# Two layers of cross-attention: a written order of steps for each engine, and another owner for parts of the exponentials and the row norm

## What was changed

ORDER and its delays give way to one table of steps for each engine and slot. Steps have new names there: A takes products out of PSUM, D is ScalarE's part of the root, R GpSimd's, G and F centre and scale one half of the rows, N0 to N5 are the parts of the normalisation, B adds the output bias, H0 and H1 load half a stack of keys and queries, E spreads the products, L loads the residual, W stores the result. All rounded high halves of the exponentials are now written by ScalarE, with a second exponential, and all low halves by GpSimd. The root's multiplications go from VectorE to GpSimd. The stack loads wait for matmuls in place of VectorE's low halves, and those of pair 0 and the spread of products have a wait more.

```diff
-ORDER = [steps.split() for steps in (
-    "X0 Y9 M1 X1 Y10 X2 Y11 S0 X3 Y0 S1 V0 X4 Y1 S2 V1 X5 Y2 S3 K0 X6 Y3 M0 K1 S4 X7 Y4 Q S5 T0 X8 Y5 V2 S6 X9 Y6 S7 X10 Y7 X11 Y8 T1",
-    "Y9 V0 M1 X0 X1 Y10 S0 Y11 V1 X2 S1 X3 Y0 X4 Y1 S2 K0 X5 Y2 S3 K1 X6 M0 Y3 Q S4 X7 Y4 V2 X8 S5 Y5 X9 X10 S6 Y6 Y7 X11 Y8 S7",
-    "Y9 V0 M1 X0 X1 Y10 S0 Y11 V1 X2 S1 X3 Y0 X4 Y1 S2 K0 X5 Y2 S3 K1 X6 M0 Y3 Q S4 X7 Y4 V2 X8 S5 Y5 X9 X10 S6 Y6 Y7 X11 Y8 S7",
-    "V0 X0 Y9 M1 X1 Y10 V1 S0 X2 Y11 V2 S1 X3 Y0 S2 K0 X4 Y1 S3 K1 X5 Y2 M0 Q X6 Y3 S4 O0 X7 Y4 S5 X8 Y5 O1 S6 X9 Y6 X10 Y7 X11 Y8 S7")]
...
-SPLIT_AT = [(4, 5, 9, 11), (8, 10, 11), (9, 10, 11), (6, 8, 10)]
-NORM_AT = (5, 6, 7, 8, 9, 10)
...
-DVE_DELAY = {'X': 2, 'K': 3, 'Q': 2, 'V': 2}
-ACT_DELAY = {'K': 0, 'Q': 0, 'V': 0}
-DVE_LO = (2, 6, 11)
-ACT_HI = (1, 3, 4, 5, 6, 7, 8, 9, 11)
-LN_AT = (0, 0)
...
+PE_STEPS = table(
+    "M1 X0 Y9 X1 X2 Y10 Y11 S0 X3 Y0 X4 S1 Y1 X5 V0 V1 S2 K0 Y2 S3 X6 X7 K1 M0 Y3 X8 S4 Q Y4 Y5 T0 S5 V2 S6 X9 X10 Y6 Y7 S7 X11 T1 Y8",
+    "V0 X0 M1 Y9 X1 Y10 V1 X2 S0 X3 Y11 S1 Y0 X4 Y1 X5 S2 K0 S3 Y2 K1 Y3 X6 X7 Y4 M0 Q S4 V2 X8 X9 Y5 S5 Y6 X10 Y7 S6 X11 Y8 S7",
+    "V0 M1 X0 X1 Y9 Y10 Y11 S0 V1 X2 S1 X3 K0 S2 X4 Y0 Y1 X5 K1 S3 X6 Y2 X7 Y3 M0 Q S4 V2 X8 Y4 S5 Y5 X9 X10 S6 Y6 Y7 X11 Y8 S7",
+    "V0 X0 Y9 M1 V1 Y10 X1 S0 X2 V2 S1 Y11 Y0 X3 X4 S2 K0 S3 K1 Y1 M0 X5 X6 Y2 Q S4 X7 X8 Y3 O0 Y4 O1 S5 Y5 X9 Y6 S6 Y7 X10 S7 Y8 X11")
+ACT_STEPS = table(
+    "X0 D M1 X1 X2 A1 X3 V0 X4 V1 P0 X5 P1 K0 X6 M0 K1 X7 Q X8 V2 T0 X9 A0 P2 X10 X11 P3 T1",
+    "V0 X0 M1 X1 X2 X3 X4 V1 A1 K0 X5 K1 X6 M0 Q X7 X8 V2 X9 P0 P1 X10 X11 P2 P3 A0",
+    "M1 X0 X1 A1 V0 V1 X2 X3 X4 K0 X5 K1 P0 M0 X6 Q X7 V2 X8 A0 X9 X10 P1 P2 P3 X11",
+    "V0 M1 X0 X1 V1 X2 V2 X3 A1 K0 X4 K1 M0 X5 X6 P0 P1 Q X7 X8 P2 X9 X10 A0 P3 X11")
+DVE_STEPS = table(
+    "S0 G0 S1 G1 V0 S2 F0 V1 N0 N1 N2 S3 N3 K0 P0 K1 F1 S4 Q P1 S5 N4 S6 N5 S7 P2 V2 P3",
+    "S0 V0 S1 V1 S2 S3 K0 K1 N0 N1 N2 N3 Q N4 S4 N5 S5 P0 S6 P1 S7 P2 P3 V2",
+    "S0 V0 V1 S1 N0 N1 S2 K0 S3 N2 K1 N3 N4 Q S4 S5 S6 P0 S7 V2 P1 P2 N5 P3",
+    "V0 S0 S1 V1 S2 V2 K0 S3 N0 K1 N1 N2 P0 S4 Q N3 O0 P1 N4 S5 N5 S6 P2 S7 O1 P3")
+POOL_STEPS = table(
+    "P0 X0 X1 R X2 X3 X4 X5 P1 X6 X7 X8 X9 X10 P2 X11 P3",
+    "X0 X1 P0 X2 X3 X4 X5 X6 X7 X8 P1 X9 X10 P2 X11 P3",
+    "X0 X1 X2 X3 P0 X4 X5 X6 X7 X8 X9 X10 P1 X11 P2 P3",
+    "B0 X0 X1 B1 X2 X3 X4 X5 X6 P0 X7 P1 X8 X9 P2 X10 P3 X11")
+SP_STEPS = table(
+    "P0 H1 P1 E P2 H0 P3 T0 W T1",
+    "H1 P0 E P1 H0 P2 P3",
+    "H1 E P0 P1 P2 L H0 P3",
+    "P0 H1 E P1 P2 P3 H0")
...
-                if HI_ON_ACT[c]:
-                    wait(act, pv_done, v * PAIRS + (c - 3))
-                    nc.scalar.activation(e_hi[:, c % 4, :], src, ACT.Exp, scale=SCALE).then_inc(e_hi_act, 1)
-
-                hi_ready(act, v, c - 3)
+                wait(act, pv_done, v * PAIRS + (c - 3))
+                nc.scalar.activation(e_hi[:, c % 4, :], src, ACT.Exp, scale=SCALE).then_inc(e_hi_act, 1)
+
                 lo_ready(act, v, c - 3)
                 nc.scalar.activation(e_ring[0:KEYS, c % 3, :], src, ACT.Exp, scale=SCALE).then_inc(exp_done, 1)
...
-            def halves(v, c):
-
-                ring, at = e_ring[0:KEYS, c % 3, :], c % 4
-                if not (HI_ON_ACT[c] and not LO_ON_DVE[c]):
-                    dve.wait_ge(exp_done, v * PAIRS + (c + 1))
-                    wait(dve, pv_done, v * PAIRS + (c - 3))
-                if not HI_ON_ACT[c]:
-                    nc.vector.tensor_copy(e_hi[:, at, :], ring).then_inc(e_hi_dve, 1)
-                if LO_ON_DVE[c]:
-                    hi_ready(dve, v, c)
-                    nc.vector.tensor_tensor(e_lo[:, at, :], ring, f32(e_hi[:, at, :]), ALU.subtract).then_inc(e_lo_dve, 1)
-
...
-            def layer_norm(i, part):
-
-
-                step = i * LN_STEPS - 2 * LN_STEPS
-                r = [rstd[0:QH, n, :] for n in range(6)]
-                if part == 0:
-                    dve.wait_ge(ln_step, step + 4)
-                    for t in range(2):
-                        nc.vector.scalar_tensor_tensor(out=y_sb[0:QH, t, :], in0=y_sb[0:QH, t, :], scalar=moments[0:QH, t, 0:1],
-                                                       in1=rows[0:QH, 1, :], op0=ALU.subtract, op1=ALU.mult).then_inc(normed, 1)
-                    nc.vector.tensor_scalar(r[2], moments[0:QH, :, 1], LN_EPS, None, ALU.add).then_inc(ln_step, 1)
-                elif part == 1:
-                    dve.wait_ge(ln_act, i * 2 - 2)
-                    nc.vector.tensor_tensor(r[3], r[1], r[1], ALU.mult).then_inc(ln_step, 1)
-                    dve.wait_ge(ln_step, step + 6)
-                    nc.vector.tensor_tensor(r[4], r[3], r[2], ALU.mult).then_inc(ln_step, 1)
-                elif part == 2:
-                    dve.wait_ge(ln_step, step + 7)
-                    nc.vector.tensor_scalar(r[5], r[4], -0.5, 1.5, ALU.mult, ALU.add).then_inc(ln_step, 1)
-                    dve.wait_ge(ln_step, step + 8)
-                    nc.vector.tensor_tensor(r[0], r[1], r[5], ALU.mult).then_inc(ln_step, 1)
-                else:
-                    dve.wait_ge(ln_step, step + 9)
-                    dve.wait_ge(normed, i * 2 - 2)
-                    for t in range(2):
-                        nc.vector.scalar_tensor_tensor(out=y_sb[0:QH, t, :], in0=y_sb[0:QH, t, :], scalar=rstd[0:QH, 0, t:t + 1],
-                                                       in1=rows[0:QH, 2, :], op0=ALU.mult, op1=ALU.add).then_inc(out_ready, 1)
+                nc.vector.bn_aggr(moments[0:QH, t, :], stats[0:QH, t:t + 1, :]).then_inc(moments_done, 1)
+
+            def centre(i, t):
+
+                dve.wait_ge(moments_done, i * 2 - 3 + t)
+                nc.vector.scalar_tensor_tensor(out=y_sb[0:QH, t, :], in0=y_sb[0:QH, t, :], scalar=moments[0:QH, t, 0:1],
+                                               in1=rows[0:QH, 1, :], op0=ALU.subtract, op1=ALU.mult).then_inc(normed, 1)
+
+            def finish(i, t):
+
+                dve.wait_ge(newton, i * NEWTON_STEPS - NEWTON_STEPS)
+                dve.wait_ge(normed, i * 2 - 3 + t)
+                nc.vector.scalar_tensor_tensor(out=y_sb[0:QH, t, :], in0=y_sb[0:QH, t, :], scalar=rstd[0:QH, 0, t:t + 1],
+                                               in1=rows[0:QH, 2, :], op0=ALU.mult, op1=ALU.add).then_inc(out_ready, 1)
 
...
+            def reciprocal_root(i):
+
+                done = i * NEWTON_STEPS - 2 * NEWTON_STEPS
+                r = [rstd[0:QH, n, :] for n in range(6)]
+                pool.wait_ge(moments_done, i * 2 - 2)
+                pool.sem_inc(stats_seen_pool, 1)
+                nc.gpsimd.tensor_scalar(r[2], moments[0:QH, :, 1], LN_EPS, None, ALU.add).then_inc(newton, 1)
+                pool.wait_ge(ln_act, i * 2 - 2)
+                nc.gpsimd.tensor_tensor(r[3], r[1], r[1], ALU.mult).then_inc(newton, 1)
+                pool.wait_ge(newton, done + 2)
+                nc.gpsimd.tensor_tensor(r[4], r[3], r[2], ALU.mult).then_inc(newton, 1)
+                pool.wait_ge(newton, done + 3)
+                pool.sem_inc(stats_seen_pool, 1)
+                nc.gpsimd.tensor_scalar(r[5], r[4], -0.5, 1.5, ALU.mult, ALU.add).then_inc(newton, 1)
+                pool.wait_ge(newton, done + 4)
+                nc.gpsimd.tensor_tensor(r[0], r[1], r[5], ALU.mult).then_inc(newton, 1)
 
...
+                        elif step == "H1":
+
+                            if it.exists(g, 3):
+                                sp.wait_ge(shifted_ready, shifted[g])
+                            load_stack((g + 1) % 2, 1)
+                        elif step == "H0":
+
+                            if it.exists(g, 2):
+                                sp.wait_ge(shifted_ready, half_shifted[g])
+                                sp.sem_inc(copies_free, 1)
+                            sp.wait_ge(proj_taken[staged[g][0]], taken[g])
+                            load_stack(g % 2, 0)
+                        elif kind == "E":
+
+                            if (it.lo, g) != (0, 3):
+                                sp.wait_ge(norm_step, quotients_done[g])
+                                sp.sem_inc(copies_free, 1)
+                            sp.wait_ge(pv_taken, pv_count[g])
+                            for part in range(2):
+                                src = pv_sb[part * DK:(part + 1) * DK, :, :].rearrange("d a (b q) -> d (a b) q", b=2)
+                                sp.dma_start(pv_wide[:, part, :], src).then_inc(wide_loaded, 16)
+                            for j in range(GROUP):
+                                one = pv_sb[2 * DK:2 * DK + 1, :, :]
+                                src = bass.AP(one.tensor, one.offset + j * SQ, [[2 * PAIR, 1], [0, DK], [1, SQ]])
+                                sp.dma_start(pv_wide[j:P:GROUP, 2, :], src).then_inc(wide_loaded, 16)
...
```

More of the change, by code:

```diff
@@ L32, with table @@
 LN_EPS = 1e-5
-ORDER = [steps.split() for steps in (
[4 rows of a table removed]
-LAG = 3
-SPLIT_AT = [(4, 5, 9, 11), (8, 10, 11), (9, 10, 11), (6, 8, 10)]
-NORM_AT = (5, 6, 7, 8, 9, 10)
```

(184 more changed lines are left out.)

66 lines of the change are left out of this document (20 added, 46 removed).

## The program it belongs to

```python
Q = query @ Wq.T + bq; K = key_value @ Wk.T + bk; V = key_value @ Wv.T + bv   # split in 16 heads
attn = softmax(Q @ K.T / sqrt(32))
x = (attn @ V) @ Wo.T + bo + query
return (x - mean(x)) / sqrt(var(x) + 1e-5) * gamma + beta
```

## Where the time went without the edit

| what | value |
|---|---|
| time, median of 3 | 1770.46 us |
| profiled execution, span | 1760.9 us |
| mean granted TensorE clock | 0.933 of full speed |
| TensorE busy | 1554.2 us (88%) |
| VectorE busy | 1281.5 us (73%) |
| ScalarE busy | 1019.2 us (58%); one exponential of a pair 0.54 us |
| GpSimd busy | 876.0 us (50%) |

### Profiler output for the unedited kernel

The page is one execution under the profiler, slowest core; times in us unless marked ns, Lnnn a source line. Parts: engine busy times, 40 slices in busy tenths (PEclk is TensorE's granted clock), DMA queues, the critical chain, the costliest instruction groups (busy, mean ns, idle before and its releaser), DMA issues.

```text
span 1760.9 us, 36469 instructions
## 1 busy us (share of the span) xinstructions
PE 1554.2 (88%) x10944; PEld 1456.4 (83%) x10944; DVE 1281.5 (73%) x1968; ACT 1019.2 (58%) x2161; POOL 876.0 (50%) x681
## 2 busy tenths in 40 slices
PE   5789899898998989898879898999989898998983
PEld 5789799797988979788778887988989897997973
DVE  3577867777676777866757778778778777778774
ACT  3566566565665656555556565665656566565652
POOL 3355545454454544545445455554455456455543
PEclk8889999898999989999889899999989899999987
DMA  5456656474755746647366565655757466575642
GB/s 148 105 92 115 124 87 118 94 114 81 115 100 93 112 82 109 122 92 133 76 129 102 121 112 91 106 109 86 113 100 113 79 105 118 83 114 100 94 57 37
DMA packets 127918, 179.59 MB, mean 102 GB/s; under 512 B 30128, under 2 KB 83504, under 8 KB 127792
## 3 DMA queue, kind: packets, MB, share of 16 engines
q1 hardware_dynamic: 127792, 178.18, 58.1%
HBM read 49.30 MB, written 11.01 MB: 34 GB/s over the span
## 4 chain that ended last, share of the span: by engine, by line
PE 50%; DVE 15%; SPq 12%; DMA 10%; issue 8%; POOL 3%; ACT 2%; DVEq 0%; ACTq 0%; POOLq 0%
PE proj L479 10%; PE proj L480 10%; PE proj L481 10%; PE sc L540 5%; PE sc L559 4%; DVE row_max L760 4%; SPq L400 4%; DMA pv_wide<-pv_sb 4%; PE pv L574 4%; PE pv L575 4%; SPq L398 4%; PE sc L541 3%; DMA q_stack<-stage_hi 2%; DVE y_sb L840 2%; SPq L444 2%
## 5 line engine op out<-in xcount | busy, mean ns | idle before, releaser
L912 POOL TENSOR_TENSOR e_lo<-e_ring,e_hi 125x448 fp32r<-125x448 f32 x576 | 721.1, 1262 | 813.4 <-ACT e_ring L689 567.5
L760 DVE TENSOR_REDUCE row_max<-sc 112x1 f32<-112x752 f32 x512 | 477.7, 933 | 209.8 <-PE sc L541 204.9
L689 ACT ACTIVATE e_ring<-sc 125x448 f32<-125x448 f32 x768 | 416.7, 544 | 30.9 <-PE sc L559 19.9
L574 PE MATMUL pv<-e_hi,v_sb 125*65 125x224 f32 x1536 | 382.1, 278 | 13.9 <-POOL e_lo L912 11.4
L575 PE MATMUL pv<-e_lo,v_sb 125*65 125x224 f32 x1536 | 377.2, 275 | 0.0
L685 ACT ACTIVATE e_hi<-sc 125x448 fp32r<-125x448 f32 x576 | 312.4, 542 | 100.1 <-PE sc L559 97.5
L559 PE MATMUL sc<-q_stack,k_stack 128*125 128x224 f32 x1536 | 311.4, 290 | 6.2 <-ACT e_ring L689 4.2
L540 PE MATMUL sc<-k_stack,q_stack 96*112 96x376 f32 x512 | 198.0, 387 | 116.5 <-DVE row_max L760 87.2
L559 PEld LDWEIGHTS sc<-q_stack,k_stack 128*125 128x125 f32 x1536 | 260.8, 198 | 25.9 <-ACT e_ring L689 18.1
L479 PE MATMUL proj<-w_hi,c_hi 128*125 128x256 f32 x768 | 230.2, 300 | 32.8 <-POOL w_lo L901 20.9
L670 ACT ACTIVATE stage_hi<-proj,cols 128x376 fp32r<-128x376 f32 (+2 forms) x192 | 102.1, 532 | 236.7 <-PE proj L481 211.4
(11 more groups left out here) (81 smaller groups left out, 2675.8 us busy)
## 6 DMA issues: line engine op xcount, KB each, us to landing
k_stack<-stage_hi SPq DMA_DIRECT2D x256, 187.5 KB, 4.3
k_stack<-stage_lo SPq DMA_DIRECT2D x128, 187.5 KB, 4.9
raw<-in_ctx_t SPq DMA_DIRECT2D x62, 375.0 KB, 3.3
q_stack<-stage_hi SPq DMA_DIRECT2D x256, 56.0 KB, 3.9
pv_wide<-pv_sb SPq DMA_DIRECT2D x128, 112.0 KB, 2.7
raw<-in_w_pieces SPq DMA_DIRECT2D x28, 256.0 KB, 3.4
q_stack<-stage_lo SPq DMA_DIRECT2D x128, 56.0 KB, 4.1
pv_wide<-pv_sb SPq DMA_DIRECT2D x256, 28.0 KB, 3.7
```

What stands on the lines that cost most here:

```text
L574: nc.tensor.matmul(target, values, e_hi[0:KEYS, c % 4, n * SQ:(n + 1) * SQ], start=(kt == 0), stop=False)
L689: nc.scalar.activation(e_ring[0:KEYS, c % 3, :], src, ACT.Exp, scale=SCALE).then_inc(exp_done, 1)
L760: nc.vector.tensor_reduce(row_max[0:QH, j // 2, qt, j % 2:j % 2 + 1], sc[0:QH, 0:2, 0:SPAN], AX.XY, ALU.max).then_inc(max_done, 1)
L912: nc.gpsimd.tensor_tensor(e_lo[:, c % 4, :], e_ring[0:KEYS, c % 3, :], f32(e_hi[:, c % 4, :]), ALU.subtract).then_inc(e_lo_pool, 1)
```

## Timing with the edit

New time over old: 1.0176, so slower.

| | time (median) | ratio to before, 95% interval |
|---|---|---|
| before | 1769.01 us | |
| after | 1798.53 us | 1.0176 [1.0144, 1.0207] |

A forecast was written before the change was run, and what follows sets the result against it. The prediction took TensorE as the bound, near the matmul rate except in each item's first slot. Half of 9 to 10 us there, 4.5 us over 15 items, gives about 68; 1770 less 68 is about 1702 us, range 1650 to 1765.

The forecast's parts named there:

- The full slots give nothing: Three of an item's four slots, already near the matmul rate: the prediction entered no gain for them.
- The sum: First slot: about 9 to 10 us per item winnable, half counted, 4.5 us over 15 items, about 68 us.
- three full slots: Slots of an item said to run near the matmul rate; in one TensorE is busy 26.38 of 27.50 us.
- The mechanism in slot 0: First slot: row norm on VectorE delays the row maximum, TensorE stands 2.87 us; spreading it and a lighter VectorE win 4.5 us per item.
- the 9 to 10 us that it saw lost in each item: First slot: 5.7 us of TensorE idle and about 5.2 us lost to the clock; about 9 to 10 us winnable.
- it stays off the bound: GpSimd, with 192 more subtractions and the root, about 1190 of 1700 us, if its results come in time.
- the rival: Value products: GpSimd's extra subtractions delay TensorE 0.5 us in each of 64 slots, nothing won, about 1802 us; slower 0.14.

## Looking back

### Why the prediction was wrong

The prediction was 1702 us, between 1650 and 1765; measured were 1798.53 us, against 1769.01 before.

**The main cause.** In the new lists of VectorE the normalisation stands ahead of row maxima, at a time when the data it needs is still on its way. VectorE waits for the transfer, and then does the normalisation's steps, with a row maximum behind them that TensorE needs; and TensorE waits for VectorE. VectorE's wait for that transfer went from 64.0 us before to 195.8 us after. With the normalisation moved behind row maxima in three lists of VectorE, and otherwise only one row maximum of slot 1 put ahead of the low half of Q, the changed kernel took 1717.43 us, 81 us less (74 by the ratios to the kernel before); with nothing but the normalisation moved one step earlier, the old kernel took 1868.29 us, where it had taken 1763.52 beside it. The transfer itself does not come later in slots 1 and 2: in one item VectorE could start on it 11.5 and 9.7 us after the slot's first scores before, 11.8 and 8.7 us after. The Trainium skill says in "PSUM — Partial Sum Buffer", section "Engine vs sequencer instructions", that the queues of ScalarE, VectorE and GpSimd are strictly first in, first out. The trace agrees: in slot 2 of the changed kernel the scores were there before 599 us and VectorE was idle, yet it took their maximum at 603.84 us, behind the reciprocals that had waited 5.01 us.

**The step that failed: "The full slots give nothing".** The sum counted on the slots that ran at the full rate to stay as they were, and looked for change only where there was a wait to win. They had hardly a wait (TensorE was idle 2.1 of 45.10 us in slots 1 and 2 of one item) because of the old order: there too VectorE waited for the transfer, 2.31 us in slot 1, but with no row maximum due behind it. That order was part of what the diff replaced. In one item of the first layer slots 1 and 2 went from 45.10 to 51.80 us, in one of the second from 43.60 to 51.60. That is 6.7 and 8.0 us lost where the prediction entered zero, against 6.5 and 1.5 us won in slot 0. For the two items the slots 0 to 2 together went from 76.80 to 77.00 us and from 72.90 to 79.40. The new lists were in the diff and said `S1 N0 N1 S2`; when the transfer lands could have been read from the trace of the kernel before, whose VectorE already waited 64.0 us for it. Nor were there three full slots in an item, as the prediction had it: slot 3 of the item at 600.70 us took 29.10 us, and TensorE waited 2.2 of them for row maxima, so that the 87.2 us of that wait over the span were not the first slot's alone.

**The mechanism in slot 0: right, the size a little high.** The prediction had the row norm's block on VectorE delay the row maxima, and put removing it, with the lighter VectorE, at 68 us, half of the 9 to 10 us that it saw lost in each item. (Of these, 5.2 us were for the clock, 18% of a stretch of 29.00 us; TensorE was busy in 23.26 of them, which makes 4.2.) With the row norm alone spread out, the kernel took 1719.75 us; with the exponentials' halves alone moved, 1718.32; with both in the old order, 1706.92, against 1763.52 (1762.73 for the last) of the kernel before beside them. That is 44, 45 and 56 us. Both act on TensorE's wait for row maxima, 87.2 us before, which the one alone brings to 52.9 us, the other alone to 57.7 and both to 47.2; so they overlap.

**GpSimd: right that it stays off the bound; the rival was named wrongly.** The prediction's strongest way to a slower kernel was GpSimd delivering its low halves late, 0.5 us in each slot, 1802 us. The time came out close to it, by another way: TensorE's wait for GpSimd at the value products was 11.4 us before and 12.6 us after, and 5.7 us with all new owners in the old order; that the total came out near 1802 us was chance. For GpSimd's load the prediction had about 1190 us; 876 and 240 are 1116, and the rest, for the root, came from no row. Measured were 1087.2 us, and with the row norm alone changed GpSimd was busy 908.1 us, 32 more than before.

**What stays open.** With the normalisation moved later the changed kernel is at 0.9759 [0.9720, 0.9799] of the time before, and the new owners in the old order at 0.9684 [0.9663, 0.9706]. So what else the change brings, the rest of the new lists and their waits, costs somewhat more than this one thing. Slot 0 of the second layer is a candidate: it won 1.5 us where the first layer's won 6.5, and its granted clock is 0.88. TensorE stands 2.19 us near its start for an exponential of ScalarE in the changed kernel, and still 2.08 us in an item of that layer with the normalisation moved later; with the new owners in the old order no such wait is seen in the same slot. Which entries of the lists do it was not tried.

### What to carry to other kernels

When a diff rewrites the order of steps, the slots that have no waits are where it can lose most: for each list, ask what the first instruction behind a row of critical ones waits for, and when that lands. An idle engine is no free engine if a wait heads its queue; an operation that depends on a transfer belongs behind those that others wait for, even if it can then start only later. Two changes that shorten the same wait are to be priced together, not added.

### What the runs showed of the hardware

A stop of TensorE was paid twice. For slots 1 and 2 of one item the changed kernel took 51.80 us and that with the normalisation moved later 46.40. Of the 5.4 us between them 2.7 are idle time of TensorE (51.80 less 45.53, against 46.40 less 42.81), and 2.7 are longer busy time for the same matmuls (45.53 against 42.81 us), at a granted clock of 0.93 against 1.00. Over the whole span it is much the same: 1799.9 less 1716.3 is 83.6 us, of which 44.8 are longer busy time (1558.3 against 1513.5 us). The lower clock is seen behind the stops. In slot 1, after the stop of 2.74 us, the granted clock from 585.49 to 588.70 us was 0.52, close to the lower of the two levels (1.2 of 2.4 GHz), and a matmul of the value products took 0.39 us there, 0.27 before. In slot 2, after the stop of 2.64 us, the clock was still 1.00 from 604.70 to 606.00 us, and 0.50 from 606.10 to 609.30. So the first matmul after a stop does not tell the clock: the score matmul after that of 2.64 us took 0.43 us, where it had taken 0.34, but at a clock of 1.00.

GpSimd's subtraction of 125x448 elements took 1262 ns on average before, 1210 ns after, and 1188 ns with all new owners in the old order; VectorE was busy 1281.5, 1002.2 and 1072.8 us. The subtractions got shorter where VectorE does less, but the last two are not in that order, and the cause was not tried.
